# The last nine units of a two-layer graph network in another order, with own homes for the last batch's states and norm

**Profiler page.** One profiled execution on the slowest core, in us unless ns is written; L12 is line 12 of the kernel. 1 busy time (PEld: TensorE's weight loads), 2 busy tenths in 40 slices (PEclk: granted clock), 3 DMA queues, 4 the chain that ended last, 5 costly groups with the idle time before them and its releaser, 6 DMA issues.

```text
span 650.7 us, 10112 instructions
## 1 busy us (share of the span) xinstructions
PE 614.7 (94%) x2922; PEld 501.0 (77%) x2922; DVE 506.9 (78%) x1153; ACT 412.0 (63%) x775; POOL 376.1 (58%) x309
## 2 busy tenths in 40 slices
PE   5589999999999999999999999999999999999973
PEld 3467778888888888888888888888888888888852
DVE  2866777788897978888797878889797888967664
ACT  4457475766758576675857667675857667555431
POOL 4426363755657576665757666575756656546252
PEclk9699999999999999999999999999999999999977
DMA  7350311223220312222130222323023130000001
GB/s 236 126 178 22 111 50 71 94 65 97 81 97 18 107 68 81 83 78 97 39 129 25 81 97 64 97 75 102 16 84 93 64 97 0 16 1 16 1 17 33
DMA packets 37423, 47.28 MB, mean 73 GB/s; under 512 B 1408, under 2 KB 18944, under 8 KB 37408
## 3 DMA queue, kind: packets, MB, share of 16 engines
q1 hardware_dynamic: 36368, 46.27, 21.7%
q10 hardware_dynamic: 944, 0.72, 0.3%
q0 software_dynamic: 96, 0.10, 0.2%
HBM read 42.90 MB, written 4.19 MB: 72 GB/s over the span
## 4 chain that ended last, share of the span: by engine, by line
PE 89%; DVE 6%; ACT 2%; DMA 1%; issue 1%; POOLq 0%; SPq 0%; DVEq 0%; ACTq 0%
PE ps_tok L1002 11%; PE ps_tok L1007 11%; PE ps_r L896 5%; PE ps_r L894 5%; PE ps_r L895 5%; PE ps_z L896 5%; PE ps_z L894 5%; PE ps_z L895 5%; PE ps_tok L889 4%; PE ps_b L894 3%; PE ps_b L896 3%; PE ps_b L895 3%; PE ps_b L889 3%; PE ps_hn L896 3%; PE ps_hn L895 3%; PE ps_hn L894 3%
## 5 line engine op out<-in xcount | busy, mean ns | idle before, releaser
L481 POOL TENSOR_TENSOR h_lo<-h,h_hi 128x512 fp32r<-128x512 f32 x64 | 82.7, 1292 | 106.3 <-ACT h_hi L518 106.3
L491 POOL TENSOR_TENSOR z_h<-z_gate,h 128x512 f32<-128x512 f32 x80 | 109.3, 1366 | 54.0 <-ACT z_gate L641 54.0
L518 ACT ACTIVATE tok_hi<-ps_tok 128x512 fp32r<-128x512 f32 x64 | 38.3, 598 | 104.3 <-PE ps_tok L889 104.3
L875 DVE SCALAR_TENSOR_TENSOR r_hn<-ps_hn,gru_bias,r_gate 128x512 f32<-128x512 f32 x80 | 59.9, 749 | 49.1 <-ACT r_gate L631 48.7
L434 POOL TENSOR_TENSOR adjt_lo<-adjt_in,adjt_hi 128x512 fp32r<-128x512 f32 x64 | 81.8, 1299 | 17.2 <-ACT adjt_hi L518 17.2
L1002 PE MATMUL ps_tok<-edges,tok_hi 128*128 (+1 forms) x320 | 89.8, 403 | 2.0 <-DVE tok_lo L657 2.0
L1007 PE MATMUL ps_tok<-edges,tok_lo 128*128 (+1 forms) x320 | 89.2, 402 | 0.0
L569 ACT ACTIVATE ps_in<-ps_in,gru_bias 128x512 f32<-128x512 f32 x80 | 52.8, 660 | 55.3 <-DVE ps_in L771 55.2
L1002 PEld LDWEIGHTS ps_tok<-edges,tok_hi 128*128 128x128 f32 x320 | 60.6, 191 | 17.0 <-DVE tok_lo L657 2.6
L1007 PEld LDWEIGHTS ps_tok<-edges,tok_lo 128*128 128x128 f32 x320 | 61.2, 191 | 14.9
L657 DVE TENSOR_TENSOR tok_lo<-ps_tok,tok_hi 128x512 fp32r<-128x512 f32 x64 | 44.2, 691 | 34.0 <-ACT tok_hi L518 31.8
(11 more groups left out here) (123 smaller groups left out, 1575.0 us busy)
## 6 DMA issues: line engine op xcount, KB each, us to landing
adjt_in<-in_adj_t_dram SPq DMA_DIRECT2D x16, 1024.0 KB, 5.2
adj_in<-in_adj_dram SPq DMA_DIRECT2D x16, 1024.0 KB, 5.6
xt_in<-in_x_t_dram SPq DMA_DIRECT2D x16, 256.0 KB, 2.6
x_in<-in_x_dram SPq DMA_DIRECT2D x16, 256.0 KB, 2.8
out_dram<-y_out SPq DMA_DIRECT2D x16, 256.0 KB, 2.3
wl_t<-in_wl_t_dram ACTq DMA_DIRECT2D x1, 320.0 KB, 6.1
wih_t<-in_w_ih_t_dram ACTq DMA_DIRECT2D x1, 192.0 KB, 3.1
whh_t<-in_w_hh_t_dram ACTq DMA_DIRECT2D x1, 192.0 KB, 8.5
```

The source lines that it names most:

```text
L481: nc.gpsimd.tensor_tensor(h_lo[made][:], h[made][:], raw(h_hi[made][:]), ALU.subtract).then_inc(s_h_lo, 1)
L491: nc.gpsimd.tensor_tensor(z_h[:], z_gate[:], h[layer][:], ALU.mult).then_inc(s_zh, 1)
L518: return nc.scalar.activation(dst, src, ACT.Copy)
L875: nc.vector.scalar_tensor_tensor(out=r_hn[:], in0=ps_hn[:], scalar=bhh_cols[:, 2:3], in1=r_gate[:], op0=ALU.add, op1=ALU.mult).then_inc(s_ ...
```

**Old kernel.**

| what | value |
| --- | --- |
| median of three runs | 653.69 us |
| profiled execution: time, span | 652.51 us, 650.7 us |
| mean granted TensorE clock | 0.977 of full speed |
| PE busy | 614.7 us, 94% of the span |
| DVE, ACT, POOL busy | 78%, 63%, 58% |
| PE busy in the last slices of the 40, in tenths | 9 9 9 7 3 |
| PE's share of the chain that ended last | 89% |

**Reference program.**

```
# x: (16, 512, 128), adj: (16, 512, 512), float32
x = layernorm(x + relu([x, (adj / rowsum(adj)) @ x] @ W0 + b0))
A = (adj != 0)
h = x
for l in range(5):                       # a "unit" is one l of one batch
    m = h @ weight[l]
    agg = A^T @ m                        # 512x512 by 512x128
    r = sigmoid(agg @ Wir + bir + h @ Whr + bhr)
    z = sigmoid(agg @ Wiz + biz + h @ Whz + bhz)
    n = tanh(agg @ Win + bin + r * (h @ Whn + bhn))
    h = (1 - z) * n + z * h
out = layernorm(x + h * mask)            # over the 128 features
```

**Patch.** The last nine units run in the order 15.0, 14.2, 15.1, 13.4, 15.2, 14.3, 15.3, 14.4, 15.4. The buffers of states 3 and 4 are swapped for batch 15 (home_of). The final norm of batch 15 uses pre1, stats1, mv1, var1, rstd1 and x1, which the first layer no longer needs then, where that of batch 14 uses pre2 to y_out. In the window of unit 15.4 the turn of batch 14's last state stands behind the state products, three of its four statistics stand where VectorE waits for the tanh, and its normalisation on VectorE stands after the moments of batch 15. Left out of the diff here are the spots on GpSimd and ScalarE where h[layer] or h[made] became h[own] or h[new], and the condition by which GpSimd makes batch 14's power in slot 2 of the window of 15.4 (before: slot 1).

```diff
@@ -27,8 +27,8 @@
 
 FIRST_WINDOWS = (((0, 0), None, None, None, (0, 1)),
                  ((0, 0), (1, 2), (0, 1), None, (1, 3)))
-LAST_WINDOWS = (((0, 0), (1, 2), (0, 1), (2, 4), (1, 3)),
-                ((1, 2), (2, 4), (1, 3), None, None),
+LAST_WINDOWS = (((0, 0), (1, 2), (0, 1), (2, 4), (0, 2)),
+                ((2, 3), (1, 3), (2, 4), None, None),
                 (None, (2, 4), None, None, None))
 
 
...
@@ -87,7 +87,28 @@
             return units_of(self.batches, self.first - 1)[SLOTS - 1]
         return self.unit(slot - 1)
 
+    def home(self, slot):
+
+        back, layer = self.unit(slot)
+        return self.home_of(self.first - back, layer)
+
+    def home_made(self, slot):
+
+        back, layer = self.unit_before(slot)
+        return self.home_of(self.first - (slot == 0) - back, layer + 1)
+
+    def home_of(self, batch, layer):
+
+        return LAYERS - 1 - layer if batch == self.batches - 1 and layer in (3, 4) else layer
+
     def next_turned(self, slot):
+
+        if self.first == self.batches and slot == 2:
+
+            return Window(self.batches, self.first + 1), 1
+        if self.first == self.batches + 1:
+
+            return None
 
         if self.first == 1 and slot in (2, 3):
 
...
@@ -392,7 +413,8 @@
                 if w.finishes():
 
                     sp.wait_ge(s_out, w.finished(1, 1))
-                    sp.dma_start(out[w.batch(3)].rearrange("(c p) d -> p c d", p=P), y_out[:]).then_inc(s_stored, 16)
+                    y = x1 if w.first == B + 2 else y_out
+                    sp.dma_start(out[w.batch(3)].rearrange("(c p) d -> p c d", p=P), y[:]).then_inc(s_stored, 16)
                 if w.loads():
                     b = w.batch(-2)
                     sp.wait_ge(s_pre1, w.prepared(1, 1))
...
@@ -442,10 +464,12 @@
                 def last_norm():
 
 
-                    pool.wait_ge(s_stored, w.freed(16))
+                    var, rstd = (var1, rstd1) if w.first == B + 2 else (var2, rstd2)
+                    if w.first <= B:
+                        pool.wait_ge(s_stored, w.freed(16))
                     pool.wait_ge(s_var2, w.finished(1, 1))
-                    nc.gpsimd.tensor_tensor(rstd2[:], var2[:], minus_half[:], ALU.pow).then_inc(s_rstd2, 1)
-                    if w.first == B + 2:
+                    nc.gpsimd.tensor_tensor(rstd[:], var[:], minus_half[:], ALU.pow).then_inc(s_rstd2, 1)
+                    if w.first > B:
 
                         return
                     nc.gpsimd.tensor_tensor(cent2[:], pre2[:], mv2[:, :, 0:1].to_broadcast([P, C, D]),
...
@@ -735,27 +761,41 @@
                     dve.wait_ge(s_last, w.finished(1, 1))
                     dve.wait_ge(s_x1_kept, w.finished(1, 1))
 
-                    dve.wait_ge(s_cent2, w.freed())
+                    if w.first < B + 2:
+                        dve.wait_ge(s_cent2, w.freed())
                     b = w.batch(3)
                     for c in range(C):
                         last = nc.vector.scalar_tensor_tensor(
-                            out=pre2[:, c, :], in0=ps_b[1][:, c * P:(c + 1) * P],
+                            out=pre[:, c, :], in0=ps_b[1][:, c * P:(c + 1) * P],
                             scalar=mask_cols[:, bass.ds(b * C + c, 1)],
                             in1=x1_kept[:, bass.ds(kept, 1), c, :].rearrange("p o d -> p (o d)"),
                             op0=ALU.mult, op1=ALU.add)
                     last.then_inc(s_end_read, 1)
 
+                pre, stats, mv, var = (pre1, stats1, mv1, var1) if w.first == B + 2 else (pre2, stats2, mv2, var2)
+
                 def moments2():
                     for c in range(C):
-                        nc.vector.bn_aggr(mv2[:, c, :], stats2[:, c, :]).then_inc(s_mv2, 1)
+                        nc.vector.bn_aggr(mv[:, c, :], stats[:, c, :]).then_inc(s_mv2, 1)
                     dve.wait_ge(s_mv2, w.finished(C, C))
-                    nc.vector.tensor_scalar(var2[:], mv2[:, :, 1], LN_EPS, None, ALU.add).then_inc(s_var2, 1)
+                    nc.vector.tensor_scalar(var[:], mv[:, :, 1], LN_EPS, None, ALU.add).then_inc(s_var2, 1)
+
+                def stats2_of(cs):
+                    for c in cs:
+                        nc.vector.bn_stats(stats[:, c, :], pre[:, c, :]).then_inc(s_stats2, 1)
 
                 def stats2_of_batch():
                     dve.wait_ge(s_end_read, w.finished(1, 1))
+                    stats2_of(range(C))
+                    dve.wait_ge(s_stats2, w.finished(C, C))
+
+                def normed(v, y, pre, mv, rstd):
+
+                    dve.wait_ge(s_rstd2, v.finished(1, 1))
                     for c in range(C):
-                        nc.vector.bn_stats(stats2[:, c, :], pre2[:, c, :]).then_inc(s_stats2, 1)
-                    dve.wait_ge(s_stats2, w.finished(C, C))
+                        last = nc.vector.tensor_scalar(y[:, c, :], pre[:, c, :], mv[:, c, 0:1],
+                                                       rstd[:, c:c + 1], ALU.subtract, ALU.mult)
+                    last.then_inc(s_out, 1)
 
                 if w.prepares():
                     ring = dve.snap(w.batch(-1) % RING)
...
@@ -763,7 +803,6 @@
                     kept = dve.snap(w.batch(3) % KEPT)
 
                 for slot in range(SLOTS):
-                    made = w.unit_before(slot)[1] + 1 if w.unit_before(slot) else None
                     if w.unit_before(slot):
 
                         dve.wait_ge(s_in_sum, w.units(slot))
...
@@ -800,18 +839,19 @@
                             moments1()
                         if slot == 4 and not w.ramps():
                             norm1()
+                    if slot == 2 and w.idles():
+                        dve.wait_ge(s_end_read, w.finished(1, 1))
+                        stats2_of((0, 1, 2))
                     if w.unit_before(slot):
 
                         dve.wait_ge(s_n, w.units(slot))
                         nc.vector.scalar_tensor_tensor(out=ps_in[:], in0=z_gate[:], scalar=1.0, in1=ps_in[:],
                                                        op0=ALU.subtract, op1=ALU.mult).then_inc(s_zm1n, 1)
-                    if slot == 1 and w.idles():
-                        pre2_of_batch()
-                        stats2_of_batch()
-                        moments2()
                     if w.unit(slot):
                         dve.wait_ge(s_agg_hi, w.units(slot + 1))
                         low_part(agg_lo[:], ps_tok[:], agg_hi[:]).then_inc(s_agg_lo, 1)
+                    if slot == 1 and w.idles():
+                        pre2_of_batch()
                     if slot == 4 and w.ramps():
                         norm1()
                         if w.first == -1:
...
@@ -825,7 +865,7 @@
                     if w.unit_before(slot):
                         dve.wait_ge(s_zh, w.units(slot))
                         dve.wait_ge(s_zm1n, w.units(slot))
-                        nc.vector.tensor_tensor(h[made][:], z_h[:], ps_in[:], ALU.subtract).then_inc(s_h, 1)
+                        nc.vector.tensor_tensor(h[w.home_made(slot)][:], z_h[:], ps_in[:], ALU.subtract).then_inc(s_h, 1)
                     if w.first == -1 and slot == 1:
                         weights()
                     if w.prepares():
...
@@ -847,13 +887,14 @@
                             stats2_of_batch()
                         moments2()
                         if w.first == B + 2:
-
-                            dve.wait_ge(s_stored, w.freed(16))
-                            dve.wait_ge(s_rstd2, w.finished(1, 1))
-                            for c in range(C):
-                                last = nc.vector.tensor_scalar(y_out[:, c, :], pre2[:, c, :], mv2[:, c, 0:1],
-                                                               rstd2[:, c:c + 1], ALU.subtract, ALU.mult)
-                            last.then_inc(s_out, 1)
+                            v = Window(B, B + 1)
+                            dve.wait_ge(s_stored, v.freed(16))
+                            normed(v, y_out, pre2, mv2, rstd2)
+                            normed(w, x1, pre1, mv1, rstd1)
+                    if slot == 2 and w.idles():
+                        stats2_of((3,))
+                        dve.wait_ge(s_stats2, w.finished(C, C))
+                        moments2()
                     if w.next_turned(slot):
                         v, s = w.next_turned(slot)
                         dve.wait_ge(s_tok_hi, v.turned(s + 1))
...
@@ -964,14 +1005,15 @@
                         pe.wait_ge(s_h0_lo, w.young(1, 1))
                     else:
                         pe.wait_ge(s_h_lo, w.until_made(slot, range(LAYERS - 1)))
+                    own = w.home(slot)
 
                     if w.first > 0 or slot > 0:
                         pe.wait_ge(s_rhn, w.units(slot))
-                    gate(ps_hn, 2, h_hi[layer], h_lo[layer], whh_hi, whh_lo, True, True)
+                    gate(ps_hn, 2, h_hi[own], h_lo[own], whh_hi, whh_lo, True, True)
                     if w.first > 0 or slot > 0:
```

(22 more changed lines are left out.)

**Effect.** The edit saved 1.0% of the run time.

With the change the kernel takes 647.48 us (median of four runs, 645.68 to 648.23) against 654.06 us for the kernel before, run beside it. The ratio is 0.990, with a 95% interval of 0.9871 to 0.9929: 4.6 to 8.4 us faster.

The account below looks back on a forecast made before the run. TensorE was taken to bound the kernel to the end of unit 15.3. Savings of 5.3 and 1.9 us, less costs of 0.5, 0.4 and 0.3 us, gave 6.0 us: from 653.7 to 647.7 us, range 645.3 to 650.0 us.

Parts of the forecast that it names:

- The gap closes: In front of 15.4, TensorE's 5.69 us wait goes, less about 0.4 us for the turn of 15.4's state: 5.3 us saved.
- More units read a state made only one slot before: In the last nine slots, two or three more units reading so fresh a state cost 0.5 us.
- The sums of 15.4 at full clock: Neighbour sums of 15.4 fall from 3.77 us at clock 0.52 to 1.86 us: 1.9 us saved.
- The turn of batch 14's last state joins TensorE's path: It leaves the gap and stands ahead of the gates of 15.4, costing 0.4 us.
- The tail, from the r gate of 15.4 to the end, grows by 0.3 us: After 15.4's gates, batch 14's norm mostly fits into VectorE's waits; misfits and two close stores cost 0.3 us.
- The strongest way to no gain: In the tail, batch 14's norm and a serialised store don't hide and give back 6.0 us, ending at 653.7 us.
- The sum from the rows: Net saving over the last units before the tail's 0.3 us: 5.3 + 1.9 - 0.5 - 0.4 = 6.3 us.

**Why the prediction was right.**

**The main cause is that unit 15.4 no longer follows directly behind 15.3, whose state it needs.** In the kernel before, TensorE had almost nothing to do while ScalarE and VectorE made that state: 5.69 us lay between the last gate product of 15.3 and the first neighbour sum of 15.4, with two turns (transposes of a state, 1.97 us together) in them, and the sums behind it ran at a granted clock of 0.52. With 14.4 between the two, TensorE is busy for 53.19 of the 53.34 us in front of 15.4, and that stage is 4.78 us shorter (58.12 before). With the new order but norm buffers shared by batches 14 and 15, the kernel took 650.08 us against 653.83 us; with all but the order changed it took 654.22 us, no gain. The rest of the gain comes from buffers of its own for batch 15's norm, and only in the new order.

Point by point:

- *The gap closes: 5.3 us.* Right. The stretch from the start of 15.3's sums to that of 15.4's was 11.74 us; an ordinary slot is 6.47 us, so 5.27 us were there to be had.
- *More units read a state made only one slot before, with one other unit between: 0.5 us.* Right in the sum. Three slots of the new order take 6.71, 6.68 and 6.72 us (in front of 15.2, 15.3 and 15.4), where the old order had one of 6.68 us; the two more cost 0.5 us, and 5.27 - 0.49 gives the 4.78 us measured. Not every such unit costs it: in each order one more slot of the kind takes 6.92 us, which is 6.47 us and the 0.44 us of batch 13's last turn. In the slot of 6.72 us TensorE was idle for only 0.06 us; the turn waits there for VectorE's new state, and starting behind that wait it takes 0.63 us, where it adds 0.44 us in a busy slot.
- *The sums of 15.4 at full clock: 1.9 us.* The size is right (3.77 to 1.86 us), the reason only for the larger part. With the gap of the kernel before filled by sixteen matmuls whose results nobody uses, so that the clock stayed at 1.00, the sums took 2.13 us: 1.64 us were the clock. The other 0.27 us were not: 0.17 us is the overlap with the product in front, which sums behind a wait lack, and 0.10 us stays open. That filling alone took the kernel to 651.68 us against 653.83 us (0.5 to 3.1 us faster), with the wait for the state left in.
- *The turn of batch 14's last state joins TensorE's path: 0.4 us.* Right: from the end of the sums to the r gate it takes 3.24 us and took 2.81 us.
- *The tail, from the r gate of 15.4 to the end, grows by 0.3 us for what doesn't fit of batch 14's norm and for two stores close together.* This is the step that missed: it measured -0.07 us (13.43 to 13.36 us), although VectorE does 2.8 us more work in it. What batch 14's norm does in the tail lay in waits. The moments ended before the last turn did, with 0.39 us of the wait left. The normalisation of 1.12 us ended just ahead of GpSimd's power for batch 15, 1.05 us, that began 0.17 us behind it. And the store of 14 was issued 1.24 us ahead of that of 15; from the last normalisation's end to the end of the span it took 2.7 us in both kernels.
- *The strongest way to no gain was that batch 14's norm doesn't hide.* It was priced at the whole 6 us. With the norms of both batches in the same buffers part of it did come onto the path: 2.7 us in the trace, 1.9 us because batch 15's residual waited for GpSimd to have read batch 14's sum, 0.7 us because the power waited until batch 14 was stored. Buffers of its own (homes), with batch 14 normalised on VectorE and not on GpSimd, took that away; the two were not run apart. So order and homes are not two gains side by side: the homes with the new placement are worth nothing in the old order (654.22 us); in the kernel before, GpSimd had read batch 14's sum 7.6 us before batch 15's residual began. In the new order they are worth 2.7 us.

The sum from the rows was 6.3 us before the 0.3 us for the tail were taken off; the traces show 6.33 us from 15.0 on. The medians differ by 6.6 us, with an interval of 4.6 to 8.4 us, so they can't tell 6.0 from 6.3.

On the clock: in the kernel before TensorE was busy to the end of 15.3's gates, then idle for 3.18 us. The stretch of 5.69 us that holds this pause had a mean granted clock of 0.72 and the sums behind it 0.52, nearly all at the lower of its two levels (1.2 and 2.4 GHz); with twelve matmuls put into that pause and four behind the turns it stayed at 1.00. The Trainium skill, TensorE: Matmul & The Clock Gate (What's actually happening), says that "the default state is throttled, and activity releases the throttle". The trace agrees: the matmuls that kept the clock up computed nothing of use.

**What to carry to other kernels.**

At the end of a software pipeline look for the last pair of stages of which the second needs the first. The wait is priced in the trace as the stretch between their starts less one ordinary slot (11.74 - 6.47 us here); the work behind it may run at a lowered clock and lacks the overlap with what stands in front, and both belong to the price (1.9 us here, 1.6 us of it the clock). If another item's stage is still to do, put it between. Then two items end close together: give the second its own buffers for whatever the first still reads or stores, and place the first one's leftover work where the engine waits anyway (2.8 us of VectorE work cost nothing here, but shared buffers cost 2.7 us). A saving of 1% at the end is best read from a point behind the start-up, which moved by up to 3.1 us between traces.

**What the runs showed of the hardware that was not expected.**

- Pauses of nearly the same length did not always lower the clock at the same point. Each trace has one or two pauses of TensorE of 3.18 to 3.20 us in front of four transposes. Behind five of them the transposes took 1.11 or 1.12 us. With the old order and the new homes, those in front of the sums of 15.4 took 0.66 us, and the clock was low from the sums on (0.50) until 637.85 us, some way into the state products, which cost 0.9 us there; with the gap filled, those of the last turn took 0.94 us. In the old order with the new homes TensorE also stood idle for 1.41 us in front of the sums, against 0.56 us in the kernel before, so the later end of the low clock may come of that; the two were not separated. A single trace prices such a pause only to some tenths of a microsecond.

```profile
630.49 0.66 PE L924 MATMUL ps_tok<-ident,h 128*128 128x128 f32 x4 [3.18 <-DVE h L862]
632.56 2.08 PE L1036 MATMUL ps_tok<-edges,tok_hi 128*128 128x512 f32 x4 [1.41 <-DVE tok_lo L677]
```

- A wait costs TensorE a little more than its idle time, even at full clock. In a busy slot four transposes take 0.60 us from start to end, but the first begins ahead of the end of the product in front, and they add 0.44 us; behind a wait they took 0.66 us, with the gap filled. The eight sums took 2.03 us from start to end and added 1.86 us in a busy slot, and took 2.13 us behind a wait. In the second case a store at 127 GB/s ran as well, and whether it or the wait made the last 0.10 us was not separated. The ends of matmuls are modelled in these traces, so tenths of this kind are rough.
